# Projections and first attention in one block, with 11 maxima among the projections' last tiles

### Which function is being tuned?

```python
def _L0_attn_ref(x, w_project, w_out):        # x = layernorm(input), 1 x 2048 x 256
    qkv = jnp.einsum('bsd,od->bso', x, w_project)
    qkv = qkv.reshape(b, s, 3, NUM_HEAD, HEAD_DIM)          # 16 heads of 16
    q, k, v = ...
    att = jnp.einsum('bhqd,bhkd->bhqk', q, k) / math.sqrt(HEAD_DIM)
    att = jnp.where(causal[None, None, :, :], jnp.float32(-1000000000.0), att)
    att = jax.nn.softmax(att, axis=-1)
    out = jnp.einsum('bhqk,bhkd->bhqd', att, v)
    return jnp.einsum('bsd,od->bso', out, w_out)
x = x + _layernorm(_L0_attn_ref(_layernorm(x), L0_attn_w_project, L0_attn_w_out))
```

### Which lines change?

The two blocks become one. `first_projections` becomes a class `Projections` whose parts are called inside the block of `narrow_attention`. All eight PSUM banks are one tensor: banks 0 to 2 hold the turned rows, 3 to 5 the tiles J, 6 and 7 the values; for attention, banks 0 to 3 are the ring of x, 4 to 6 the scores of H and S, and 7 the output. The order of the start is a new list, `OPEN`, with one part for each quad. In the last part 11 steps x and the first R stand among the tiles: eight x between the first tile and the last two, then R and three x behind them. These twelve steps use only banks 0 to 2; from then on the ring has four. The first scores H wait for all tiles and values to be taken. The first R stands two x earlier than before, and the first H has 23 x ahead of it, as before. SyncE loads the last quad's operands behind the rows of the first R, where it loaded them ahead of them.

```diff
+    OPEN = ["TJJVVTJJ", "JJVVTJJ", "JJVVTJJ", "JxxJxxVxxVxxJJRxxx"]
     FIRST = (
-        "xxxxxxxxxxRxxxxxxxxxxxxxHxSxxxHSRHS...
+        "xxxxxxxxxxxxHxSxxxHSRHS...
...
+    def bank(self, e):
+        return e % 3 if e < self.early else (e - self.early) % 4
+
+    def emptied(self, e):
+        if e < self.early + 3:
+            return max(0, e - 2)
+        return e - 3 if e >= self.early + 4 else 0
...
-        M = ctx.enter_context(nc.psum_tensor("n_M", [P, RING, TQ], F32))
-        S = ctx.enter_context(nc.psum_tensor("n_S", [P, BANKS, TQ], F32))
-        O = ctx.enter_context(nc.psum_tensor("n_O", [P, TQ], F32))
+        banks = ctx.enter_context(nc.psum_tensor("n_M", [P, 8, TQ], F32))
+        M, S, O = banks[:, 0:4, :], banks[:, 4:4 + BANKS, :], banks[:, 7, :]
+        project = Projections(nc, ctx, sh, x_in, weights, ops, V, [banks[:, i, :] for i in range(3)], banks[:, 3:6, :],
+                              banks[:, 6:8, :].rearrange("p r (b d) -> p r b d", b=2))
...
-                ops.load(sp, 0, NQ - 1)
+                project.sync(sp)
                 for step in plan.steps:
                     if step[0] == "R":
                         max_rows(step[1])
+                        if step[1] == 0:
+                            project.first_operands(sp, NQ - 1)
                         if step[1] == 1:
+                            project.tiles_taken(sp)
                             ops.load(sp, 1)
...
+                project.gpsimd(pool)
+                project.masks_made(pool)
+                project.raw_taken(pool)
                 pool.memset(vp.rearrange("p r b h c -> p (r b h c)"), 0.0).then_inc(s_ones, 1)
...
+                project.rows_taken(pool)
                 values(0)
                 values(1)
...
-                    if e >= RING:
-                        pe.wait_ge(s_free, e - RING + 1)
-                    return M[:, e % RING, :]
+                    if plan.emptied(e):
+                        pe.wait_ge(s_free, plan.emptied(e))
+                    if e == plan.early + 3:
+                        project.tiles_taken(pe)
+                    return M[:, plan.bank(e), :]
...
                         if single >= BANKS:
                             pe.wait_ge(s_exp, single - BANKS + 1)
+                        elif single == 0:
+                            project.tiles_taken(pe)
+                            project.rows_taken(pe)
...
+                opening = iter(plan.steps[:plan.opening])
+                project.tensor(pe, plan.OPEN, lambda: do(next(opening)))
+                for step in plan.steps[plan.opening:]:
+                    do(step)
```

More of the change, by code:

```diff
@@ L321, in low_weights @@
         pool.tensor_tensor(self.wL[n], self.wS[n], self.wH[n], ALU.subtract).then_inc(self.low_w[n], 1)
-def first_projections(nc, sh, x_in, weights, ops, V):
+class Projections:
     JRING, VRING = 3, 2
@@ L329, in first_projections, with __init__ @@
     PER, ROWS, EARLY = len(TILES), BQ // 2, 2
-    with ExitStack() as ctx:
+    QKV, REST = slice(0, 3 * D), slice(3 * D, 4 * D)
+    def __init__(self, nc, ctx, sh, x_in, weights, ops, V, banks, J, R):
         sem = lambda n: ctx.enter_context(nc.semaphore("f_" + n))
[L333 to L474, removed]
@@ new lines, in __init__ @@
+        self.sh, self.weights, self.ops, self.V, self.J, self.R = sh, weights, ops, V, J, R
+        self.wS = sh.Y[:, 0:NB // 2, :].rearrange("p b d -> p (b d)").rearrange("p (c o) -> p c o", c=C)
+        self.norm = Norm(nc, ctx, sh, x_in, banks)
+        self.s_load, self.s_late, self.s_wh, self.s_wl, self.s_clear = (
+            sem(n) for n in ("load", "late", "wh", "wl", "clear"))
+        self.s_tile, self.s_high, self.s_low, self.s_rows, self.s_out, self.s_ones = (
+            sem(n) for n in ("tile", "high", "low", "rows", "out", "ones"))
@@ new lines, in tiles_taken, with rows_taken, masks_made, raw_taken @@
+    def tiles_taken(self, eng):
+        eng.wait_ge(self.s_low, NQ * self.PER)
+    def rows_taken(self, eng):
+        eng.wait_ge(self.s_out, NQ * self.ROWS)
+    def masks_made(self, eng):
+        eng.wait_ge(self.s_ones, 9)
+    def raw_taken(self, eng):
+        eng.wait_ge(self.s_wl, 2)
+    def first_operands(self, sp, q):
+        sp.wait_ge(self.s_low, q * self.PER + self.EARLY)
+        self.ops.load(sp, 0, q)
+    def sync(self, sp):
+        def between(g):
+            if g == 0:
+                sp.dma_start(self.wS[:, :, self.QKV], self.weights[:, :, self.QKV]).then_inc(self.s_load, 16)
+        self.norm.sync(sp, between)
+        sp.dma_start(self.wS[:, :, self.REST], self.weights[:, :, self.REST]).then_inc(self.s_late, 16)
+        sp.wait_ge(self.s_clear, 4)
+        for q in range(NQ - 1):
+            self.first_operands(sp, q)
@@ new lines, in gpsimd @@
+    def gpsimd(self, pool):
+        s_ones = self.s_ones
+        self.ops.clear(pool, self.s_clear)
+        pool.wait_ge(self.s_clear, 4)
+        late, ahead = self.ops.masks(self.sh)
+        for n in range(3):
+            pool.memset(ahead[:, n, :], 0.0).then_inc(s_ones, 1)
+        pool.wait_ge(s_ones, 3)
+        for n, shift in enumerate((0, P // 2, -P // 2)):
+            pool.affine_select(out=ahead[:, n, :], in_=ahead[:, n, :], compare_op=ALU.is_ge, fill=MASKED,
+                               base=-shift, pattern=[[1, P]], channel_multiplier=-1).then_inc(s_ones, 1)
+        pool.wait_ge(s_ones, 6)
+        half = P // 2
+        pool.tensor_copy(late[:, 0, :], ahead[:, 0, :]).then_inc(s_ones, 1)
+        pool.wait_ge(s_ones, 7)
+        pool.tensor_copy(late[0:half, 1, :], ahead[0:half, 1, :]).then_inc(s_ones, 1)
+        pool.wait_ge(s_ones, 8)
+        pool.tensor_copy(late[half:P, 1, :], ahead[half:P, 2, :]).then_inc(s_ones, 1)
@@ new lines, in tensor, with tile, values @@
+    def tensor(self, pe, order, maximum):
+        def tile(q, n):
+            e = q * self.PER + n
+            group, which = self.TILES[n]
+            if e >= self.JRING:
+                pe.wait_ge(self.s_low, e - self.JRING + 1)
+            o, ts = which * D + group * P, slice(q * TQ, (q + 1) * TQ)
+            passes = [x for c in range(C) for x in split_passes(
+                self.ops.wH[:, c, o:o + P], self.ops.wL[:, c, o:o + P], self.sh.xH[:, c, ts], self.sh.xL[:, c, ts])]
+            for i, (x, y) in enumerate(passes):
+                m = pe.matmul(self.J[:, e % self.JRING, :], x, y, start=(i == 0), stop=(i == len(passes) - 1))
+            m.then_inc(self.s_tile, 1)
+        def values(q, n):
+            e = q * self.ROWS + n
+            if e >= self.VRING:
+                pe.wait_ge(self.s_out, e - self.VRING + 1)
+            for b in range(2):
+                xs, o = slice((2 * e + b) * P, (2 * e + b + 1) * P), slice(2 * D, 3 * D)
+                passes = [x for c in range(C) for x in split_passes(
+                    self.sh.xH[:, c, xs], self.sh.xL[:, c, xs], self.ops.wH[:, c, o], self.ops.wL[:, c, o])]
+                for i, (x, y) in enumerate(passes):
+                    m = pe.matmul(self.R[:, e % self.VRING, b, :], x, y, start=(i == 0), stop=(i == len(passes) - 1))
+            m.then_inc(self.s_rows, 1)
+        turned = 0
+        for q, part in enumerate(order):
+            tiles = rows = 0
+            for letter in part:
+                if letter == "T":
+                    self.norm.turn(pe, turned)
+                    turned += 1
+                    if turned == 1:
+                        pe.wait_ge(self.s_wl, 1)
+                elif letter == "J":
+                    if tiles == 0:
+                        self.norm.columns_ready(pe, q + 1)
+                    tile(q, tiles)
+                    tiles += 1
+                elif letter == "V":
+                    if rows == 0:
+                        self.norm.columns_ready(pe, q + 1)
+                    values(q, rows)
+                    rows += 1
+                else:
+                    maximum()
@@ new lines, in tile_of, with scalar, take, ahead @@
+    def tile_of(self, q, n, part):
+        group, which = self.TILES[n]
+        return self.ops.tiles[group][part][:, which, q * TQ:(q + 1) * TQ]
+    def scalar(self, act, order, maximum):
+        wH, wS = self.ops.wH, self.wS
+        def take(q):
+            tiles = rows = 0
+            for letter in order[q]:
+                if letter == "J":
+                    n, e = tiles, q * self.PER + tiles
+                    act.wait_ge(self.s_tile, (q + 1) * self.PER if self.TILES[n][0] else e + 1)
+                    act.activation(self.tile_of(q, n, 0), self.J[:, e % self.JRING, :], ACT.Copy,
+                                   scale=1.0 if self.TILES[n][1] else self.ops.HD ** -0.5).then_inc(self.s_high, 1)
+                    tiles += 1
+                elif letter == "V":
+                    e = q * self.ROWS + rows
+                    act.wait_ge(self.s_rows, e + 1)
+                    act.copy(self.V[:, 2 * e:2 * e + 2, :], self.R[:, e % self.VRING]).then_inc(self.s_out, 1)
```

(83 more changed lines are left out.)

### What does the profiler show before the change?

One profiled execution on the slowest core, in us unless ns is written; L12 is line 12 of the kernel. 1 busy time (PEld: TensorE's weight loads), 2 busy tenths in 40 slices (PEclk: granted clock), 3 DMA queues, 4 the chain that ended last, 5 costly groups with the idle time before them and its releaser, 6 DMA issues. The chain is left out here.

```text
span 1137.5 us, 21291 instructions; the slowest of 8 cores (1123.5 to 1137.5 us)
## 1 busy us (share of the span) xinstructions
PE 1054.5 (93%) x7528; PEld 787.0 (69%) x7528; DVE 773.0 (68%) x1755; ACT 652.2 (57%) x1337; POOL 253.7 (22%) x360
## 2 busy tenths in 40 slices
PE   4988999999999999999999878999999999984896
PEld 3754454545455454568898777889888888884796
DVE  4478899999999998655555546465555555543696
ACT  4525677778778778744555434454444444433674
POOL 5010122212222220122233425123113113001100
PEclk9968999999999999979999988999999999996898
DMA  3123050432505040110010001010110110004860
GB/s 111 40 33 43 21 64 19 61 43 36 67 21 61 21 54 2 26 56 1 2 38 1 2 14 52 1 38 1 37 38 1 38 37 13 8 1 169 232 215 10
DMA packets 27268, 49.14 MB, mean 43 GB/s; under 512 B 4891, under 2 KB 20957, under 8 KB 25053
## 3 DMA queue, kind: packets, MB, share of 16 engines
q1 hardware_dynamic: 27165, 47.78, 19.1%
HBM read 34.59 MB, written 0.33 MB: 31 GB/s over the span
## 5 line engine op out<-in xcount | busy, mean ns | idle before, releaser
L829 DVE TENSOR_REDUCE x_own<-n_M 128x1 f32<-128x512 f32 (+3 forms) x640 | 347.7, 603 | 29.1 <-PE n_M L688 17.6
L714 PE MATMUL n_S<-queries,keys 64*128 64x512 f32 (+2 forms) x640 | 194.3, 436 | 0.6 <-DMA queries<-oL 0.6
L688 PE MATMUL n_M<-keys,queries 62*128 62x512 f32 (+2 forms) x640 | 191.2, 427 | 3.5 <-PEq L343 2.3
L796 ACT ACTIVATE X<-n_S 128x512 f32<-128x512 f32 (+3 forms) x320 | 154.6, 543 | 62.0 <-PE n_S L714 60.2
L796 ACT ACTIVATE N<-n_S 128x512 f32<-128x512 f32 (+3 forms) x320 | 150.0, 536 | 49.3 <-PE n_S L714 48.3
L714 PEld LDWEIGHTS n_S<-queries,keys 64*128 64x128 f32 x640 | 96.6, 190 | 76.0 <-ACT N L796 36.3
L688 PEld LDWEIGHTS n_M<-keys,queries 62*128 62x128 f32 x640 | 100.7, 192 | 66.2 <-DVE x_own L829 55.7
L1637 ACT CAST w_ptH<-w_TR 128x512 fp32r<-128x512 f32 x80 | 46.9, 586 | 104.4 <-PE w_TR L1553 104.4
L1570 PE MATMUL w_O<-w_rowsH,w_ptH 128*128 128x256 f32 x320 | 96.2, 301 | 3.8 <-DVE w_ptL L1751 3.2
L1500 PE MATMUL w_S<-xH,w_reach 128*128 128x512 f32 x256 | 89.3, 401 | 1.7 <-DVE w_reach L1703 1.4
L1570 PE MATMUL w_O<-w_rowsL,w_ptH 128*128 128x256 f32 x320 | 90.2, 282 | 0.0
(11 more groups left out here) (301 smaller groups left out, 2505.1 us busy)
## 6 DMA issues: line engine op xcount, KB each, us to landing
e_wS<-in_expert_weights SPq DMA_DIRECT2D x4, 1920.0 KB, 21.9
X<-in_L_attn_x SPq DMA_DIRECT2D x8, 512.0 KB, 5.3
e_wS<-in_expert_weights SPq DMA_DIRECT2D x2, 1536.0 KB, 13.7
e_gate<-gates SPq DMA_DIRECT2D x4, 704.0 KB, 19.3
queries<-oL SPq DMA_DIRECT2D x128, 2.0 KB
mask_own<-in_L_gate_up SPq DMA_DIRECT2D x8, 256.0 KB, 2.8
keys<-xH SPq DMA_DIRECT2D x16, 128.0 KB, 4.6
queries<-xH SPq DMA_DIRECT2D x16, 128.0 KB, 5.4
```

What stands on the lines that cost most here:

```text
L688: m = pe.matmul(out[:, 0:max(width, 2 * P)], ops.side(queries, h)[:, p % 2, i * P:(i + 1) * P], ops.side(keys, h)[:, p % 2, c * TQ:c * TQ ...
L714: m = pe.matmul(S[:, single % BANKS, at:TQ], ops.side(keys, h, 2)[:, p % 2, j * P:(j + 1) * P], ops.side(queries, h, 2)[:, p % 2, qi * TQ ...
L796: act.activation(probs[plan.slot[n]][:, h, at:TQ], S[:, single % BANKS, at:TQ], ACT.Exp)\
L829: dve.tensor_reduce(pieces[:, k % 2, h, i % BQ, c:c + 1], src[:, 0:width], AX.X, ALU.max)\
```

### How long did it take before?

| | before |
|---|---|
| median of 3 runs | 1139.51 us |
| the profiled execution's own time | 1139.26 us |
| its span, slowest core (core 3) | 1137.5 us |
| spans of the eight cores | 1123.5 to 1137.5 us |
| TensorE busy | 1054.5 us (93%) |
| VectorE busy | 773.0 us (68%) |
| ScalarE busy | 652.2 us (57%) |
| GpSimd busy | 253.7 us (22%) |

### Did it help?

The kernel needs nearly the same time, 0.28% less.

The kernel after the change takes 1135.57 us in the median of 10 runs (1133.47 to 1138.65), against 1139.47 us before. The ratio is 0.9972 with a 95% interval of 0.9961 to 0.9984, so about 3.2 us are gone (1139.5 x 0.0028), and the change is faster by more than its measurement is uncertain.

What follows compares the result with a forecast made beforehand. The limit passes from TensorE in the projections' last quad to VectorE in early attention. Saving 4.5 us, less about 2.4 us delay, gives about 2 us, perhaps 0.5 us more from the clock: 1137.0 us, range 1131.5 to 1141.0.

Steps and rivals of the forecast that it cites:

- The sum of the chain: VectorE at the block's end: 1.04 + 3.42 = 4.5 us saved, about 2.4 us of delay paid, about 2 us gained.
- The delay: Last tiles on TensorE: eight steps among them, estimated at about 0.3 us each, delay them by about 2.4 us.
- The last three maxima gain nothing: Behind the last tiles: the third needs a bank the first R must free, which VectorE reaches after takes of 1.29 us.
- The 1.04 us of idle time at the block's end: Between projections and attention: VectorE idles 1.04 us, which the change removes and counts as saved.
- all later work is a chain of full engines: After early attention: engines stay full, so the gain of about 2 us should reach the kernel's end.
- the meeting: Between projections and attention: TensorE idles 2.28 us and VectorE 1.04 us; the change removes this.
- The strongest way to the other side: A small wait lowers the clock earlier or moves the 100 to 110 us dip, costing 3 to 4 us: about 1142 us.
- Some of the half-speed stretch may go, for perhaps 0.5 us: Early attention, granted clock 0.50: part of this stretch may vanish, for perhaps 0.5 us more gain.

### Why was the prediction right?

The prediction was 1137.0 us, with a range of 1131.5 to 1141.0 us; measured were 1135.57 us. The direction and the main mechanism held, one term was mis-sized, and one step was wrong in what it promised. That the forecast gain of 2.5 us (2 us of the chain and 0.5 us of the clock) is near the measured 3.2 us owes something to luck: the 0.5 us isn't shown, and no term stood for the 0.8 us by which the slowest core drew nearer to the mean.

**The main cause of the gain is the eight maxima moved in among the last tiles.** They took 3.4 us of VectorE behind the tiles, where VectorE sets the pace; among the tiles they fill its idle time ("hidden" below; its busy time from 50 to 60 us rose from 3.13 to 5.65 us). With the blocks joined and no maximum among the tiles, the kernel's ratio to the kernel before is 1.0013 [0.9994, 1.0032] and its mean over the cores 1132.8 us. With the eight maxima moved in and nothing else altered it is 0.9979 [0.9968, 0.9989] and 1129.4 us. That is 3.3 us for the eight maxima; 1.5 us of it stand at 75 us, where the reduction that closes the second unit's maxima comes at 72.54 us in place of 74.06 us, and the rest came later, together with less time at 1.2 GHz (88.6 and 81.5 us over the whole kernel, in the mean of all runs). Where TensorE is made to wait until all tiles are taken, the eight maxima are worth 1.6 us (1131.9 to 1130.3 us).

**The sum of the chain** (1.04 us of idle time and 3.42 us of maxima saved, 2.4 us of delay paid, about 2 us gained) came out at 2.5 us, by the reduction that closes the second unit's maxima (75.06 to 72.57 us). The delay was mis-sized: eight steps held the last tiles up by 2.2 us (60.35 to 62.5 us in the median of the cores), not 2.4 us. The idle time was read on the slowest core; on six of the eight it was 0.79 us. With the means over the cores the sum is 0.85 + 3.34 - 2.2 = 2.0 us, so 0.5 us came from elsewhere. Smaller gaps of VectorE shrank too: before, it idled another 0.30 us at 69 us (core 3), and on core 4 0.30 us at 68 us and 0.41 us at 74 us; after, 0.19 us at 67 us (core 7). That the price of a step is paid per step, and its value is its length on VectorE, was tested: with only the four shortest hidden, 1.17 us of maxima against 1.2 us of delay, nothing was gained at 75 us (74.08 us, against 74.06 us with none hidden).

**"The last three maxima gain nothing"** (those that stand behind the first R and all tiles): held, in so far as their order is worth nothing. With the first R two steps later the same reduction stood at 72.54 us, against 72.57 us. TensorE waits about 2 us there in either order. A kernel without these three ahead was not tried.

**The 1.04 us of idle time at the block's end** was counted as gain that reaches the end, "all later work is a chain of full engines". This step failed when it is taken alone. With the two blocks joined and no maximum hidden, VectorE's idle time was gone and the second unit closed 1.0 us earlier, but the mean over the cores ended at 1132.8 us, against 1131.6 us before. In the traces the lead was lost between 88 and 140 us, where VectorE also waits for TensorE and TensorE's mean time at 1.2 GHz was 9.4 us in place of 7.2 us. Over the whole kernel and all runs that time was 88.6 us, against 83.8 us before (standard errors 1.4 and 0.7). That the lower clock took the lead back fits both numbers and is argued, not tried. Beside hidden maxima the end of the meeting gains 0.8 us (1130.3 to 1129.4 us, uncertain by 0.3 us). A lead did reach the end of attention's units, near 478 us, from 140 us on, and not always from 75 us on.

**The strongest way to the other side**, a dip of the clock in a dearer place for 3 to 4 us, did not come in the change, whose mean time at 1.2 GHz from 88 to 142 us is 7.2 us, as before, and 79.8 us over the whole kernel, against 83.8 us. More time at 1.2 GHz did come in the two kernels with a lead of only 1 us at 75 us, which lost it. Why those two have more of it is open.

**"Some of the half-speed stretch may go, for perhaps 0.5 us"** is not shown. The stretch begins later: the granted clock from 60 to 70 us was 0.62 before and 0.86 after on the slowest cores, and 0.68 and 0.77 in the mean of the eight, which makes 1.9 us less at 1.2 GHz. But VectorE sets the pace there: from 65.0 to 79.1 us its maxima in the kernel after (core 7) follow each other with no wait above 0.2 us, and then it waits 1.44 us for TensorE. The busy shares alone don't show this, as from 70 to 80 us TensorE is busy for 10.00 of 10 us too. From 88 to 142 us the time at 1.2 GHz is the same before and after.

The device time fell by more (3.2 us by the ratio) than the mean over the cores (2.4 us), as the slowest core is now nearer to the others: 4.7 us above the mean, 5.9 us before. All three kernels with eight hidden maxima show 4.7 us, the three with fewer or none 5.5 to 6.5 us. At 140 us the cores lie 2.5 us apart after the change and 4.0 us before. Why hidden maxima bring the cores together was not tried.

The Trainium skill, page "TensorE: Matmul & The Clock Gate", Part 1, section "What's actually happening", says that the array's clock has two states, half rate when idle and full rate when busy, chosen by TensorE's own recent activity. The traces agree: in the kernel after (core 7) TensorE waits from 100.65 to 102.56 us for a mask that VectorE builds behind its maxima, and the granted clock is 1.00 up to 101 us, 0.65 from 101 to 102 us and 0.50 from 102 to 108 us.

### What carries over to other kernels?

Work moved into an engine's idle time is worth its length on the engine that sets the pace later, less the delay that it brings to the engine that sets the pace now; so move the long pieces, where the price is per piece (eight maxima of 0.24 to 0.65 us at about 0.3 us each paid; the four shortest alone, of 0.24 to 0.38 us, did not). Follow a gain with a marker on the pacing engine (a short instruction that closes a piece of its work) through the stages behind it, on all cores, before calling it a gain: a lead of 1 us at 75 us was gone at 140 us. Where a kernel's time is that of the slowest core, compare the mean over the cores too, as it scatters less (standard errors of 0.2 to 0.5 us here, 0.4 to 0.8 us for the time).

### What did the runs show of the hardware?

Taking away the meeting of the engines was worth nothing by itself: the 1.0 us that it gave at 75 us was gone at 140 us, with more time at 1.2 GHz in between. In the kernel after, the dip of the clock that begins between 100 and 105 us stands, on every core, behind a wait of TensorE for VectorE of 1.9 us. Here is that wait in the kernel after (timeline, core 7), and the clock (third number from the end) in the two windows from its middle on:

```profile
100.15 0.50 PE L779 MATMUL n_M<-queries,keys 64*128 64x512 f32 x1
102.56 1.68 PE L835 MATMUL n_M<-x_own,Y 128*128 128x34 f32 x7 [1.91 <-DVE x_own L893]
```

```profile
101.00:102.00 1.00, 0.00 (x0) 0.00 (x0) 1.00 (x3) 0.50 (x2) 0.00 (x0) 0.65 0.00 0
102.00:103.00 1.00, 0.44 (x3) 0.47 (x3) 0.41 (x3) 0.00 (x0) 0.00 (x0) 0.50 0.00 0
```

The length of the wait doesn't give the length of the dip. In the kernel before, a wait of 1.75 us on core 5 was followed by 3.4 us at 1.2 GHz, and one of 1.72 us on core 3 by 6.8 us.

Between the reductions that close the third and the seventh unit's maxima (about 88 to 140 us), where TensorE and VectorE are both near full, more time at 1.2 GHz went with less than half of itself in time: with 3.4 us at that clock the stretch took 49.8 to 50.1 us, with about 10.2 us it took 52.1 to 52.9 us, so about 2.7 us more for 6.8 us more at half speed, where a stretch that TensorE alone limits would lose 3.4 us. The whole kernel shows the same: over the eight cores of 24 runs of the kernel before, a core's span grows by 0.38 us for each us more at 1.2 GHz. That VectorE's own work hides the difference was not tried.

A maximum over 512 columns out of PSUM took 0.65 us (1.29 us for two), the same as the scaled subtraction of 512 columns that takes a tile (1.29 us for two). The Trainium skill, page "VectorE: DVE Perf Modes", section "Rules for kernel authors", calls `tensor_reduce` VectorE's slowest operation; here it is no slower than that other one.
